# Causal mask of an attention block: an add to the scores in PSUM becomes a multiply of the probabilities in SBUF

**Profiler page.** How to read it: one execution, slowest core, us unless ns; L and a number is a source line. 1 busy time by engine, 2 the same in 40 slices (tenths; PEclk the granted TensorE clock), 3 DMA queues, 4 the chain that set the end, 5 groups by cost and what they waited for, 6 DMA issues and landing times.

```text
span 3591.7 us, 31643 instructions; the slowest of 8 cores (3570.5 to 3591.7 us)
## 1 busy us (share of the span) xinstructions
PE 2035.3 (57%) x10753; PEld 909.4 (25%) x10753; DVE 1180.0 (33%) x2235; ACT 470.3 (13%) x915; POOL 56.2 (2%) x110
## 2 busy tenths in 40 slices
PE   3666637661998465566656666665555553443443
PEld 1232313220443122222222222222222221111111
DVE  3565512222222333333333223333111111444444
ACT  0000000000000233322223333333000000000000
POOL 1000000000001000000000000000000002000000
PEclk9777767775999788788777787888777776665666
DMA  5111040006112700010000000000222225111111
GB/s 107 47 36 47 24 73 12 15 12 111 48 47 73 138 18 18 18 24 22 26 18 18 18 18 18 18 18 7 82 88 88 88 88 113 47 47 71 70 47 71
DMA packets 87653, 175.33 MB, mean 49 GB/s; under 512 B 56624, under 2 KB 58832, under 8 KB 77264
## 3 DMA queue, kind: packets, MB, share of 16 engines
q1 hardware_dynamic: 72432, 134.37, 11.5%
q0 software_dynamic: 15072, 38.94, 6.9%
HBM read 153.50 MB, written 58.72 MB: 59 GB/s over the span
## 4 chain that ended last, share of the span: by engine, by line
PE 49%; DVE 20%; DMA 11%; issue 8%; ACT 8%; DVEq 2%; another core or an unknown queue 2%; POOL 1%; ACTq 0%; SPq 0%; POOLq 0%
PE PS L144 49%; DVE AB L144 12%; ACT AB L144 6%; DVE AF L144 6%; DMA AF<-x 3%; DVE PS L144 2%; DMA AF<-x_spill 2%; DMA out<-AF 2%; DVEq L144 1%; DMA AB<-qa 1%; POOL AB L144 1%; ACT AF L144 1%; DMA AB<-kva 1%; DMA AB<-kvbv 1%
## 5 line engine op out<-in xcount | busy, mean ns | idle before, releaser
L144 PE MATMUL PS<-AB 128*128 128x512 bf16 (+5 forms) x10753 | 2035.3, 346 | 1549.2 <-DVE AB L144 909.8
L144 PEld LDWEIGHTS PS<-AB 128*128 128x128 bf16 (+2 forms) x10753 | 909.4, 105 | 2674.7 <-issue 2188.3
L144 DVE CAST AB<-PS 128x512 bf16<-128x512 f32 (+1 forms) x592 | 392.2, 678 | 814.1 <-PE PS L144 813.4
L144 ACT ACTIVATE AB<-PS,AF 128x512 bf16<-128x512 f32 x640 | 414.2, 685 | 358.9 <-PE PS L144 183.2
L144 ACT ACTIVATE AF<-AF 128x1 f32<-128x1 f32 (+2 forms) x240 | 47.3, 203 | 2405.7 <-DVE AF L144 1521.0
L144 DVE TENSOR_TENSOR PS<-PS,AF 128x128 f32<-128x128 f32 x256 | 76.6, 299 | 666.7 <-PE PS L144 666.7
L144 DVE TENSOR_TENSOR AF<-PS,AF 128x512 f32<-128x512 f32 x64 | 39.7, 682 | 261.8 <-PE PS L144 261.8
L144 DVE SCALAR_TENSOR_TENSOR AB<-AF 128x1536 bf16<-128x1536 f32 (+2 forms) x64 | 114.4, 1788 | 5.6
L144 DVE TENSOR_REDUCE AF<-PS 1x1 f32<-1x512 f32 (+1 forms) x144 | 89.0, 623 | 76.8 <-PE PS L144 76.6
L144 DVE COPY AF<-PS 128x3 f32<-128x3 f32 (+3 forms) x144 | 49.4, 389 | 155.1 <-PE PS L144 155.1
L144 DVE SCALAR_TENSOR_TENSOR AF<-PS,AF 128x512 f32<-128x512 f32 x64 | 43.6, 744 | 159.3 <-PE PS L144 159.3
(11 more groups left out here) (23 smaller groups left out, 80.9 us busy)
## 6 DMA issues: line engine op xcount, KB each, us to landing
AF<-x SPq DMA_DIRECT2D x32, 1024.0 KB, 7.1
x_spill<-AF SPq DMA_DIRECT2D x16, 1024.0 KB, 4.6
AF<-x_spill SPq DMA_DIRECT2D x16, 1024.0 KB, 4.9
out<-AF SPq DMA_DIRECT2D x16, 1024.0 KB, 4.3
q_spill<-AB SPq DMA_DIRECT2D x24, 512.0 KB, 2.6
AB<-qb POOLq DMA_DIRECT2D x12, 768.0 KB, 32.4
AB<-ow POOLq DMA_DIRECT2D x16, 512.0 KB, 51.8
AB<-q_spill SPq DMA_DIRECT2D x16, 512.0 KB, 4.2
```

The lines of the kernel that those rows point to most:

```text
L144: ins = getattr(e, name)(*args, **kw)
```

**Starting point.**

| what | value |
|---|---|
| time, median of 3 runs | 3601.83 us (3599.56 to 3701.78) |
| the profiled execution's own time | 3593.18 us |
| its span, slowest core | 3591.7 us |
| busy TensorE matmul, whole span | 2035.3 us (57%) |
| busy VectorE, whole span | 1180.0 us (33%) |
| busy ScalarE, whole span | 470.3 us (13%) |
| attention, 1170 to 2560 us of the span: PE, DVE, ACT busy | 811.90, 439.97, 429.02 us of 1390 us |
| granted TensorE clock in that stretch | 0.79 of full speed |

**Task.**

```python
scores = jnp.einsum('bqhd,bkhd->bhqk', q, k) * scale      # head dim 128 + 64
causal = jnp.tril(jnp.ones((T, T), bool))
scores = jnp.where(causal, scores, jnp.finfo(scores.dtype).min)
probs = jax.nn.softmax(scores, axis=-1)
attn = jnp.einsum('bhqk,bkhd->bqhd', probs, v)
```

**Modification.** The additive mask (0 or -1e9, f32) on the diagonal 128 x 128 block of the scores, ahead of the exponential, is left out. In its place VectorE multiplies the same block of the probabilities, in SBUF, with a 0/1 mask in bf16, after the exponential. The value product of the diagonal block waits for that multiply. A constant of 128 x 128 bf16 is loaded at the start; the old one is still loaded.

```diff
+        p.dma("sync", B(O_T01, 128), tril01_h, "dc")
...
-            def emit_pv(j, eb, qg0, s_exp):
+            def emit_pv(j, eb, qg0, s_exp, v_mask):
                 for i in range(j, NTC):
-                    if i == j or (i % 4 == 0 and i // 4 > qg0):
+                    if i == j:
+                        p.wait("tensor", "sa", s_exp[i // 4])
+                        p.wait("tensor", "vc", v_mask)
+                    elif i % 4 == 0 and i // 4 > qg0:
                         p.wait("tensor", "sa", s_exp[i // 4])
...
                     t_st = p.tpub()
-                    if qg == qg0:
-                        p.wait("vector", "tn", t_st)
-                        dg = PB(bk, 128 * (j % 4), 128)
-                        p.op("vector", "tensor_add", dg, dg, F(F_TRILQ, 128))
-                        v_mask = p.vpub()
-                        p.bank_rd_vc[bk] = v_mask
-                        p.wait("scalar", "vc", v_mask)
                     p.wait("scalar", "tn", max(t_st, ebuf_free[j % 2]))
                     p.op("scalar", "activation", B(eb + 512 * qg, 512), PB(bk),
                          ACT.Exp, bias=ST(S_NEGMS), scale=SCALE)
                     s_exp[qg] = p.spub()
                     p.bank_rd_sa[bk] = s_exp[qg]
+                    if qg == qg0:
+                        dcol = eb + 128 * j
+                        p.wait("vector", "sa", s_exp[qg])
+                        p.op("vector", "tensor_tensor", B(dcol, 128), B(dcol, 128),
+                             B(O_T01, 128), ALU.mult)
+                        v_mask = p.vpub()
                 if pv_args is not None:
                     emit_pv(*pv_args)
-                pv_args = (j, eb, qg0, list(s_exp))
+                pv_args = (j, eb, qg0, list(s_exp), v_mask)
```

More of the change, by code:

```diff
@@ L35 @@
 O_MB = 720
+O_T01 = 880
 O_LN1 = 1024
@@ L197, in build @@
     trilq_h = nc.inline_tensor(trilq_np, "trilqc").ap()
+    tril01_np = np.where(np.arange(128)[None, :] >= np.arange(128)[:, None],
+                         1.0, 0.0).astype(ml_dtypes.bfloat16)
+    tril01_h = nc.inline_tensor(tril01_np, "tril01c").ap()
     ep_np = np.zeros((NE, NE * RK), dtype=ml_dtypes.bfloat16)
@@ L635, in build @@
                 s_exp = [0] * 4
+                v_mask = 0
                 for qg in range(qg0, 4):
```

**Effect.** Faster: a run takes 3.4% less time than it did.

The kernel takes 3477.69 us (median of 10 runs) against 3601.92 us (median of 10) before: 124.2 us less, a ratio of 0.966 with a 95% interval of 0.9635 to 0.9686. The profiled execution took 3477.31 us with a span of 3475.8 us; its recording helper stands at L145, one line lower than before.

The account below looks back on a forecast made before the run. Attention was taken to be held by latency, not any engine's total. 15 tiles x 16 heads x 0.45 us = 108 us off 3601.8 us, plus a few us of clock, gave 3490 us, range 3462 to 3530 us.

Parts of the forecast that it names:

- this ring: Attention loop per key tile: scores, mask, exponential, next scores into the freed bank; one turn takes 3.50 us.
- The price of a tile: Mask in each turn of the attention loop: 0.30 us of work plus a 0.15 us hop, 0.45 us off.
- the 2% in the chain of waits: Masks' share of the span in the profile, all of their 76.6 us, read as all 256 on the chain.
- hidden behind the next tile's scores: Multiply in the probabilities: its consumer, the value sums, is issued after the next tile's scores, at least 0.43 us later.
- that last tile: Last tile of a head: nothing hides the multiply, so it still pays about the same 0.45 us.
- the strongest way to the other side: Value sums on TensorE wait every tile, handing 0.45 us back; time stays about 3600 us; within 2% given 0.08.
- TensorE's clock: Last turns of a head: denser work may keep the clock up, up to 0.43 us each, 20 us; a few counted.

**Why the prediction was right.**

**The main cause.** TensorE's scores go into one of two PSUM banks; there VectorE added the mask, then ScalarE took the exponential, and only then could the next scores have the bank. The mask was a step of this ring and left it; that is the gain. The kernel went from 3601.92 to 3477.69 us, ratio 0.966. With the multiply kept exactly as it is, and only the next scores made to wait for it, the time came back to 3571.58 us against 3593.6 us of the kernel before on that chip (ratio 0.9941), and a tile with three score groups took 3.48 us again, as against 3.04 us with the change and 3.50 us before.

**The price of a tile.** The prediction put it at 0.45 us: 0.30 us of work and a hop of 0.15 us, from the mask's end to ScalarE's start. It is 0.46 us in tiles of three, two and one score groups (3.50 to 3.04 and 1.98 to 1.52 us). The division into work and hop was right too: with the add kept on one column of 128 the work fell by 132 ns, the turn by 0.13 us and the time by 35.2 us (3558.38 us against 3593.6 us), and the rest of the price stayed. One reading was too broad: from the 2% in the chain of waits the prediction took it that all 256 masks are on the chain, and the chain itself holds 237 of them, 73.6 us. It changed nothing in the sum, since the step from the eighth tile to the ninth, where the chain goes past the mask, fell by the same 0.46 us (2.98 to 2.52 us).

**Where the multiply went.** The prediction said that it would be hidden behind the next tile's scores, but for the last tile of each head. TensorE's value products (probabilities times values), grouped by shape, with the idle time before them, in the kernel after:

```profile
L145 PE MATMUL PS<-AB 128*128 128x129 bf16 x2176 | 167.0, 221 | 17.2 <-DVE AB L145 17.2
```

That is about one wait of 1.08 us a head (17.2 / 16), at its last tile, and most of it is the exponential. Before, they waited 19.0 us on ScalarE. With the multiply left out altogether (3466.64 us against 3593.6 us) the turn of a tile with two score groups is 1.52 us all the same, and only the end of a head is about 0.3 us shorter; the prediction had put that last tile at 0.45 us. So the strongest way to the other side, value products that hand the 0.45 us back in every tile, didn't occur: the value products of a tile are in TensorE's queue behind scores that don't need the multiply.

**The term that was mis-sized.** 15 tiles x 16 heads x 0.46 us is 110 us; 124 us came off. The prediction counted about 4 us for TensorE's clock, out of up to 20 us in the last tiles of a head. Added over the tiles of a head, the mean steps fell by 7.73 us; 15 x 0.46 = 6.90 us of it is the mask, and the other 0.83 us, 13 us over 16 heads, is about what was missing. Of it 0.30 us lies in the last three steps and 0.44 us in the first two, which the prediction hadn't counted. At the ends of a head gain and loss about cancel: the first exponential comes 0.46 us sooner, the copies behind the last exponential start 0.31 us later, and the work between two heads takes 0.31 us longer, which no run explains. The timeline at the start of a head before, the second tile's first score group (PEld is the load of its keys, the DVE row its mask):

```profile
1976.09 0.14 PEld L144 LDWEIGHTS PS<-AB 128*128 128x128 bf16 x2 [0.95 <-issue]
...
1977.24 0.30 DVE L144 TENSOR_TENSOR PS<-PS,AF 128x128 f32<-128x128 f32 x1 [4.04 <-PE PS L144]
```

After, the same load, and the exponential that follows the scores:

```profile
1983.08 0.13 PEld L145 LDWEIGHTS PS<-AB 128*128 128x128 bf16 x2 [0.95 <-issue]
...
1983.80 1.31 ACT L145 ACTIVATE AB<-PS,AF 128x512 bf16<-128x512 f32 x2 [0.21 <-PE PS L145]
```

From load to result it took 1.15 us before, with TensorE at 1.2 GHz, and 0.72 us after, at 2.4 GHz. At the other end of a head the single score group took 1.12 us from its start to the mask before, and 0.69 us to the exponential after:

```profile
2014.94 0.76 PE L145 MATMUL PS<-AB 128*128 128x512 bf16 x5 [0.70 <-ACT AB L145]
...
2015.63 0.69 ACT L145 ACTIVATE AB<-PS,AF 128x512 bf16<-128x512 f32 x1 [0.83 <-PE PS L145]
```

In front of these scores TensorE had been idle for 0.70 us, and 0.95 us in the kernel before. The next table counts, of the 16 heads of each profiled core, those in which the granted clock was at 2.4 GHz when a tile's first exponential began (at the first tile it was in none, at the third to thirteenth in all):

| tile | before | after | multiply back on the ring |
|---|---|---|---|
| second | 6 | 16 | 2 |
| fourteenth | 11 | 16 | 15 |
| fifteenth | 6 | 16 | 4 |
| sixteenth | 0 | 5 | 3 |

With the multiply put back on the ring the surplus came back too: the steps of a head grew by 7.03 us, 0.87 us more than 14 tiles x 0.44 us. So the clock went up and down with the waits of the ring; no run changed the clock alone.

**What to carry to other kernels.**

Where a chain of engines goes round once per tile, look for the smallest step in it and ask who needs its result: a step that only a later consumer needs can go beside the ring, and the gain is its work and its hop, though the engine itself was far from busy (VectorE was 33% busy over the span). Making such a step smaller in place gives only the part that scales with the data, here 0.13 of 0.46 us. Check where the consumer stands in its own engine's queue: work that doesn't need the step has to be ahead of it, and the last tile has none.

**What the runs showed of the hardware that was not expected.**

- The step from VectorE to TensorE has two sizes. At a head's last tile TensorE starts 0.14 us after the multiply ends; where the next scores wait for the multiply it starts 0.25 us after it. In the first case the wait for VectorE is the last of two before the matmul, in the second a wait for ScalarE, long met, follows it. That the order of the waits is the cause was not tried.
- VectorE's small operations are mostly fixed cost. In PSUM, f32, one column took 167 ns and 128 columns 299 ns: 1.04 ns a column. In SBUF, bf16, 128 columns took 225 ns and 2048 columns 1219 ns: 0.52 ns a column. The Trainium skill, "VectorE: DVE Perf Modes", section "The perf-mode tier table", says that an operation on two tensors runs at twice the base rate on bf16 in SBUF and at the base rate with any operand in PSUM. The trace agrees (0.52 against 1.04 ns a column), but at this size the cheaper operand is worth only 74 ns.
- With the ring shorter, the tiles of two score groups are bounded by TensorE itself. The chain of waits after, in the ninth to twelfth tile (columns: start, length, what):

```profile
2004.10 0.14 issue
2004.24 6.17 PE PS L145 x50
2010.40 0.02 issue
```

  Four tiles hang together on TensorE alone for 6.17 us, where the chain before went through the mask, the exponential and the scores in turn. A still shorter ring should bring little there; that was not tried.
